# An AdaLN block with chunked attention and routed experts: routing and expert stage joined, gathers ahead of the scatter-adds, and the first norm's weight folded into the values

## What was changed

1. `stage_route` and `stage_experts` become one block, `stage_ffn`. POOL waits only for a new semaphore `slot_rows`, raised right after `slot_row` is written. SP issues the first weights behind the two logit loads. The logits, their work copy and the exponentials lie in the `rows` buffers.
2. POOL issues all 64 gathers first, then all adds. ADDED is 7, so 28 adds instead of 20, and PE sums 9 experts (36 marks instead of 44). The adds go in two halves: groups 0 and 1 of the seven experts in turn, then groups 2 and 3. Each group has its own semaphore, and an add waits for the landing of the add of the same group one expert before.
3. SP loads the rows of group n when that group's adds have landed, not when all have.
4. The values are scaled: rho = sqrt(pf^2 + eps) per channel, made in setup (a DVE square, an ACT root). In the front a second ACT instruction multiplies `v_pad` by rho in place, behind a wait for the first one's write; it raises `silu_v`, for which POOL and DVE wait, while the PSUM bank is freed by the first one (`v_raw`). Since o is linear in v, o comes out scaled by rho, so the back sums plain squares (the multiply by `pf_sq` goes), and `Wo` is scaled by pf * norm_o_w / rho.

```diff
 stage_setup, ACT:
+            act.wait_ge(norm_squared, 1)
+            act.activation(g.rho[:, :], g.w_norm[:, 2:3], ACT.Sqrt, bias=g.eps_ln[:, :]).then_inc(rho_ready, 1)
             act.wait_ge(row_ready, 1)
 stage_setup, DVE:
             dve.wait_ge(w_in, 16 * len(weights))
+            dve.tensor_tensor(g.w_norm[:, 2:3], g.w_norm[:, 0:1], g.w_norm[:, 0:1], ALU.mult).then_inc(norm_squared, 1)
...
-            then(dve.tensor_tensor(g.w_norm[:, 2:3], g.w_norm[:, 0:1], g.w_norm[:, 1:2], ALU.mult))
+            dve.wait_ge(rho_ready, 1)
+            then(dve.reciprocal(g.w_norm[:, 2:3], g.rho[:, :]))
+            then(dve.tensor_tensor(g.w_norm[:, 2:3], g.w_norm[:, 2:3], g.w_norm[:, 0:1], ALU.mult))
+            then(dve.tensor_tensor(g.w_norm[:, 2:3], g.w_norm[:, 2:3], g.w_norm[:, 1:2], ALU.mult))
             then(dve.tensor_scalar(g.Wo[:, :], g.Wo[:, :], g.w_norm[:, 2:3], None, ALU.mult))
-            then(dve.tensor_tensor(g.pf_sq[:, :], g.pf_sq[:, :], g.pf_sq[:, :], ALU.mult))
-            then(dve.tensor_scalar(g.pf_sq[:, :], g.pf_sq[:, :], RMS_EPS, None, ALU.add))
 stage_front, ACT:
-                    act.activation(v_pad[t % 2][:, :, FIR_S - 1:], by_seq(ps_p[bank["v", t]][:, :]), ACT.Silu).then_inc(s["silu_v"], 1)
+                    act.activation(v_pad[t % 2][:, :, FIR_S - 1:], by_seq(ps_p[bank["v", t]][:, :]), ACT.Silu).then_inc(s["v_raw"], 1)
+                    need(act, s["v_raw"], t)
+                    act.activation(v_pad[t % 2][:, :, FIR_S - 1:], v_pad[t % 2][:, :, FIR_S - 1:], ACT.Copy, scale=g.rho[:, :]).then_inc(s["silu_v"], 1)
 stage_back, DVE:
                     need(dve, s["sq_ready"], t)
-                    dve.tensor_tensor(heads(sq), heads(sq), g.pf_sq[:, :].unsqueeze(1).broadcast_to([P, NI, DH]), ALU.mult).then_inc(s["sums_step"], 1)
-                    need(dve, s["sums_step"], t)
                     dve.tensor_reduce(sums[:, :], heads(sq), AXX, ALU.add).then_inc(s["sums_ready"], 1)
...
-ADDED = 5
+ADDED = 7
 stage_ffn, SP:
+            def load_rows(n):
+                sp.wait_ge(added[n], 16 * ADDED)
+                for q in range(NQ):
+                    sp.dma_start(rows[n % 2][:, q, :, :], batch_rows(n, q)).then_inc(rows_in[n % 2], 16)
...
-            sp.wait_ge(s["added"], 16 * NGR * ADDED)
             for n in range(2):
-                for q in range(NQ):
-                    sp.dma_start(rows[n][:, q, :, :], batch_rows(n, q)).then_inc(rows_in[n], 16)
+                load_rows(n)
             for n in range(NGR):
                 for q in range(NQ):
                     need(sp, s["sum_added"], NQ * n + q)
                     sp.dma_start(batch_rows(n, q), rows[n % 2][:, q, :, :]).then_inc(rows_out[n % 2], 16)
                 if n + 2 < NGR:
                     sp.wait_ge(rows_out[n % 2], 16 * NQ)
-                    for q in range(NQ):
-                        sp.dma_start(rows[n % 2][:, q, :, :], batch_rows(n + 2, q)).then_inc(rows_in[n % 2], 16)
+                    load_rows(n + 2)
 stage_ffn, POOL:
-            def add(t):
-                need(pool, s["added"], t - 1, 16 * NGR)
-                need(pool, s["y_done"], t)
-                for n in range(NGR):
-                    pool.indirect_dma_start(flat_out, ...).then_inc(s["added"], 16)
+            def add(e, n):
+                need(pool, s["y_done"], e)
+                need(pool, added[n], e - 1, 16)
+                pool.indirect_dma_start(flat_out, ...).then_inc(added[n], 16)
+            pool.wait_ge(s["slot_rows"], 1)
             for t in range(E):
                 gather(t)
-                if t >= 5 and t % 2 == 1 and (t - 5) // 2 < ADDED:
-                    add((t - 5) // 2)
-            for t in range((E - 4) // 2, ADDED):
-                add(t)
+            for half in range(2):
+                for e in range(ADDED):
+                    for n in range(2):
+                        add(e, 2 * half + n)
 stage_ffn, DVE (the route's list, now ahead of the experts' list in one block):
             then(dve.tensor_copy(g.slot_row[:, :, :].rearrange("p e (t b) -> p t b e", t=2), ...))
+            dve.engine_nop().then_inc(s["slot_rows"], 1)
```

More of the change, by code:

```diff
@@ L1407, in stage_experts @@
         rows = [k.sb(f"rows{u}", [P, NQ, S // P, D]) for u in range(2)]
+        lg, work = rows[0][:, 0:2, :, :].rearrange("p t c d -> p t (c d)"), rows[0][:, 2:4, :, :].rearrange("p t c d -> p t (c d)")
+        junk = rows[1][:, 0:2, :, :].rearrange("p t c d -> p t (c d)")
+        best = k.sb("best", [P, 2, CAP])
+        at = k.sb("at", [P, 2, CAP], U32)
+        atf = k.sb("atf", [P, 2, CAP])
+        neg, tot, rest = k.sb("neg", [P, 2]), k.sb("tot", [P, 2]), k.sb("rest", [P, 2])
+        turned = k.sb("turned", [P, 2, CAP])
         ps_x, ps_y = k.ps("pe_x"), k.ps("pe_y")
@@ L1429, in _ @@
         def _(sp):
+            def load_rows(n):
+                sp.wait_ge(added[n], 16 * ADDED)
+                for q in range(NQ):
+                    sp.dma_start(rows[n % 2][:, q, :, :], batch_rows(n, q)).then_inc(rows_in[n % 2], 16)
+            for t in range(2):
+                sp.dma_start(lg[:, t, :], a.route[8 * t:8 * t + 8].rearrange("b e s -> (b e) s")).then_inc(s["route_in"], 16)
             for t in range(E):
@@ L1527, in _ @@
         def _(act):
+            act.wait_ge(s["neg_ready"], 1)
+            for t in range(2):
+                act.activation(junk[:, t, :], lg[:, t, :], ACT.Exp, bias=neg[:, t:t + 1], accum_out=tot[:, t:t + 1])
+            for t in range(2):
+                last = act.activation(best[:, t, :], best[:, t, :], ACT.Exp, bias=neg[:, t:t + 1])
+            last.then_inc(s["exp_ready"], 1)
             for t in range(E):
@@ L1558, in weigh, with then @@
                 last.then_inc(s["y_done"], 1)
+            done = 0
+            def then(*ins):
+                nonlocal done
+                done += len(ins)
+                for x in ins:
+                    x.then_inc(s["route_step"], 1)
+                dve.wait_ge(s["route_step"], done)
+            dve.wait_ge(s["route_in"], 32)
+            for r in range(CAP // 8):
+                cols = slice(8 * r, 8 * r + 8)
+                src = [(lg if r == 0 else work)[:, t, :] for t in range(2)]
+                then(*[dve.max(best[:, t, cols], src[t]) for t in range(2)])
+                then(*[dve.max_index(at[:, t, cols], best[:, t, cols], src[t]) for t in range(2)])
+                if r < CAP // 8 - 1:
+                    then(*[dve.match_replace(work[:, t, :], best[:, t, cols], src[t], -3.0e38) for t in range(2)])
@@ new lines, in _ @@
+            then(dve.tensor_scalar(neg[:, :], best[:, :, 0], -1.0, None, ALU.mult))
+            dve.engine_nop().then_inc(s["neg_ready"], 1)
+            then(dve.tensor_copy(atf[:, :, :], at[:, :, :]))
+            then(*[dve.tensor_scalar(atf[:, t, :], atf[:, t, :], g.row_base[:, t:t + 1], None, ALU.add) for t in range(2)])
+            then(*[dve.transpose(turned[:, t, :], atf[:, t, :]) for t in range(2)])
+            then(dve.tensor_copy(g.slot_row[:, :, :].rearrange("p e (t b) -> p t b e", t=2),
+                                 turned[:, :, :].rearrange("p t (b e) -> p t b e", b=2)))
@@ new lines, in _ @@
+            dve.engine_nop().then_inc(s["slot_rows"], 1)
+            then(dve.tensor_copy(atf[:, :, :], at[:, :, :]))
+            then(*[dve.transpose(turned[:, t, :], atf[:, t, :]) for t in range(2)])
+            then(dve.tensor_copy(g.slot_tok[:, :, :].rearrange("p e (t b) -> p t b e", t=2),
+                                 turned[:, :, :].rearrange("p t (b e) -> p t b e", b=2)))
+            dve.wait_ge(s["exp_ready"], 1)
+            then(dve.reciprocal(tot[:, :], tot[:, :]))
+            then(*[dve.tensor_scalar(best[:, t, :], best[:, t, :], tot[:, t:t + 1], None, ALU.mult) for t in range(2)])
@@ new lines, in _ @@
+            then(dve.reduce_sum(rest[:, :], best[:, :, :], AXX))
+            then(dve.tensor_scalar(rest[:, :], rest[:, :], 1e-9, None, ALU.add))
+            then(dve.reciprocal(rest[:, :], rest[:, :]))
+            then(*[dve.tensor_scalar(best[:, t, :], best[:, t, :], rest[:, t:t + 1], None, ALU.mult) for t in range(2)])
+            then(*[dve.transpose(turned[:, t, :], best[:, t, :]) for t in range(2)])
+            then(dve.tensor_copy(g.slot_w[:, :, :].rearrange("p e (t b) -> p t b e", t=2),
+                                 turned[:, :, :].rearrange("p t (b e) -> p t b e", b=2)))
```

94 lines of the change are left out of this document (13 added, 81 removed).

## The computation

```
h = layernorm(x) * (1 + ca) + sa
q, k, v = silu(causal_conv4(h @ Wq, Wk, Wv));  beta = sigmoid(h @ Wb)
delta   = delta rule over chunks of 32 tokens, 8 heads of 16 (linear in v)
o = w0 * fir3(v) + w1 * fir31(v) + w2 * delta + p * v      # gates w, p from h; also linear in v
o = rms(o, norm_pf_w);  o = rms(o, norm_o_w)               # rms(x, w) = x / sqrt(mean(x^2) + eps) * w
x = x + ga * (o @ Wo)
h = layernorm(x) * (1 + cb) + sb
for each sequence and each of 16 experts: softmax over the 512 tokens, the 32 best tokens,
    weights normalised over those 32
y = (silu(h[tok] @ w1[e]) * (h[tok] @ w2[e])) @ w3[e] * weight
out = x + gb * scatter_add(y at tok)
```

## The kernel as it stood

| | us |
|---|---|
| median of 3 runs | 1034.27 (1031.11 to 1034.35) |
| the profiled execution's own time | 1034.05 |
| its span | 1032.3 |
| PE busy | 816.8 (79%) |
| DVE busy | 776.1 (75%) |
| ACT busy | 457.4 (44%) |
| POOL busy | 131.3 (13%) |

### Profiler output for the unedited kernel

One profiled execution on the slowest core, in us unless ns is written; L12 is line 12 of the kernel. 1 busy time (PEld: TensorE's weight loads), 2 busy tenths in 40 slices (PEclk: granted clock), 3 DMA queues, 4 the chain that ended last, 5 costly groups with the idle time before them and its releaser, 6 DMA issues. The chain is left out here.

```text
span 1032.3 us, 43867 instructions
## 1 busy us (share of the span) xinstructions
PE 816.8 (79%) x19697; PEld 514.0 (50%) x19697; DVE 776.1 (75%) x1683; ACT 457.4 (44%) x868; POOL 131.3 (13%) x179
## 2 busy tenths in 40 slices
PE   3889999989899889999655566979887309686886
PEld 2344565555555555555555454545443105454586
DVE  7265998988989889999978449998988365554462
ACT  4687656556656556555310203556566311111100
POOL 2000000000000000000000000101111037777100
PEclk9999999999999899999976666988887858988999
DMA  3400111110110101010000029444453223444444
GB/s 114 72 32 22 33 40 34 41 50 29 50 35 30 39 29 40 24 40 30 30 14 14 24 65 307 123 116 117 108 131 61 56 64 93 94 90 92 110 125 126
DMA packets 95907, 70.77 MB, mean 69 GB/s; under 512 B 18232, under 2 KB 82408, under 8 KB 95720
## 3 DMA queue, kind: packets, MB, share of 16 engines
q1 hardware_dynamic: 88680, 61.41, 21.4%
q0 software_dynamic: 4928, 5.51, 2.9%
q10 hardware_dynamic: 2112, 1.05, 0.3%
HBM read 40.00 MB, written 27.93 MB: 66 GB/s over the span
## 5 line engine op out<-in xcount | busy, mean ns | idle before, releaser
L715 PE MATMUL ps_p<-hT,Wconv 128*128 128x512 f32 x384 | 191.7, 628 | 7.9 <-PEq L114 7.1
L823 DVE TENSOR_TENSOR f_L<-f_L,f_prod 128x60 f32<-128x60 f32 (+14 forms) x240 | 121.3, 505 | 8.3
L820 DVE TENSOR_TENSOR f_prod<-f_L 128x60 f32<-128x60 f32 (+14 forms) x240 | 118.7, 495 | 6.0
L715 PEld LDWEIGHTS ps_p<-hT,Wconv 128*128 128x128 f32 x384 | 69.4, 194 | 79.5 <-issue 73.8
L1455 POOL DMA_INDIRECT got<-xh_dram,slot_row x64 | 61.8, 966 | 54.1 <-POOLq L1309 34.9
L1532 ACT ACTIVATE act_g<-pe_g 128x512 f32<-128x512 f32 x32 | 17.4, 595 | 113.6 <-PE pe_g L1502 113.6
L1480 PE MATMUL pe_x<-ident,got 128*128 128x128 f32 x64 | 12.3, 325 | 59.9 <-DMA got<-xh_dram,slot_row 59.9
L529 POOL COPY f_v_pad<-f_v_pad 128x32 f32<-128x32 f32 x15 | 4.5, 297 | 395.2 <-ACT f_v_pad L616 395.2
L681 PE MATMUL ps_a<-f_TT,f_r 32*32 32x64 f32 x2048 | 39.6, 242 | 18.6 <-DVE f_r L851 9.9
L681 PEld LDWEIGHTS ps_a<-f_TT,f_r 32*32 32x32 f32 x2048 | 36.7, 123 | 28.1 <-issue 17.8
L1159 PE MATMUL b_ps_y<-b_v_rest,fir 32*32 32x64 f32 x768 | 42.3, 286 | 3.6 <-DMA b_v_rest<-v_tok_dram 3.6
(11 more groups left out here) (323 smaller groups left out, 2062.1 us busy)
## 6 DMA issues: line engine op xcount, KB each, us to landing
w<-in_L_ffn_w_dram SPq DMA_DIRECT2D x48, 128.0 KB, 2.4
s_tok_dram<-f_s_tok SPq DMA_DIRECT2D x16, 256.0 KB, 2.0
o_tok_dram<-f_o_tok SPq DMA_DIRECT2D x16, 256.0 KB, 2.1
b_s_in<-s_tok_dram SPq DMA_DIRECT2D x16, 256.0 KB, 2.9
b_o_in<-o_tok_dram SPq DMA_DIRECT2D x16, 256.0 KB, 3.5
b_x_in<-_attn_hidden_states_dram SPq DMA_DIRECT2D x64, 64.0 KB, 2.1
out_dram<-b_x SPq DMA_DIRECT2D x64, 64.0 KB, 1.8
xh_dram<-b_xh SPq DMA_DIRECT2D x64, 64.0 KB, 1.8
```

The source lines that it names most:

```text
L715: last = pe.matmul(ps[:, :], g.Wconv[:, which, tap, :], tokens(t, tap), start=(tap == 0), stop=(tap == TAPS - 1))
L820: dve.tensor_tensor(tmp, M[:, :, m + 1:, m:m + 1].broadcast_to([P, 2, rows, cols]), M[:, :, m:m + 1, 0:cols].broadcast_to([P, 2, rows, col ...
L823: dve.tensor_tensor(M[:, :, m + 1:, 0:cols], M[:, :, m + 1:, 0:cols], tmp, ALU.add).then_inc(s["solved"], 1)
```

## Timing with the edit

Change in run time: -2.8%.

The changed kernel took 1003.26 us, the median of 4 runs (1000.89 to 1008.26), and the kernel before 1032.69 beside it. The ratio is 0.9722, with a 95% interval from 0.9679 to 0.9766. The forecast was 999 us, within a range of 986 to 1012. The profiled execution took 1002.72 us for a span of 1000.9.

What follows compares the result with a forecast made beforehand. It took POOL's in-order gathers and adds to bound the expert stage, then PE's marks the end. Last stage −36.6, setup +0.2, front +2.2, back −0.7 make −34.9 from 1034.05: 999 us, range 986 to 1012.

Steps and rivals of the forecast that it cites:

- Part 1: Routing and experts in one block, gathers first: POOL starts 3.8 us earlier, expert 15's transposes come 34.8 us earlier.
- Part 2: Last stage, nine experts for PE, seven for adds: PE saves 7.1 us; stage ends at 995.7, 36.6 us less.
- Bounds for all waits together: POOL's adds waiting for the same group's previous landing: between 0 and 22.7 us in all, taken as 4 us.
- (3): Of the 4 us of add waits, 3 for two pitches of the second half at 5.4 us, beside rows traffic.
- rival A: Last stage: each add's pitch is its landing, 4.7 us; stage ends at 1005.0, kernel takes 1008 us; chance 0.16.
- The loads and stores: SP's queue at the end, from group 2's landing to group 3's rows being in: 14.8 us.
- The back's term, −0.7: Back: removing DVE's multiply gains only in the unit without a layer norm, −0.7 us (0 to −10.5).
- Rival C: Back: the removed multiply was on the path, 9.8 us more gain, kernel takes 989 us; chance 0.08.
- The front's term, +2.2: Front: ACT's added instruction per unit delays DVE's transpose of the values, +2.2 us in all (0 to 9.3).
- B: Front: ACT's added instruction is on the path in every unit, 9.6 us instead of 2.2, 1007 us; chance 0.09.
- E: Last stage: slower than before, from add landings of 6.5 us; at 7.0 the kernel takes 1041 us; chance 0.03.
- D: Last stage: POOL's adds and DVE's marks exclude each other, 9.6 us more, 1009 us; chance 0.06.

Runs made afterwards that it cites:

- the second reduction: Changed kernel with an additional reduction of the squares, into a tile nobody reads, where the back's multiply stood: 1004.56 us, ratio 0.9692 to the kernel before.
- the later timing: The changed kernel, unaltered, timed again at a later time: 1009.41 us (6 runs), ratio 0.9756 to the kernel before.
- six with the stores first: Changed kernel with ADDED = 6 and SP's stores of group 1 ahead of its loads of group 2: 999.34 us, later 994.95 beside 1009.41 for the changed kernel.
- the one with six adds: Changed kernel with ADDED = 6 (24 adds by POOL, 40 marks by PE): 995.80 us, ratio 0.9622 to the kernel before.

## Afterwards

### Why the prediction was right, and where its steps failed

The range held the time, and the direction and the new bound at the end were right. The steps of the last stage, each in us from the end of the write of `slot_row`, of the forecast and of the profiled execution:

| step | forecast | measured |
|---|---|---|
| first add (all gathers issued) | 81.6 | 81.0 |
| transposes of expert 15 | 92.5 | 92.3 |
| first sum | 106.9 | 106.8 |
| PE's sums done | 147.5 | 146.3 |
| group 2 landed, loads issued | 138.1 | 144.8 |
| rows of group 3 in | 152.9 | 160.7 |
| end | 159.1 | 167.2 |

1. **Part 1 was right** to 0.6 us in each step: POOL's list had been the bound, an expert costs PE 5.66 us, and the clock stayed at 1.00.
2. **Part 2 was right for PE** (8 marks of 0.893 us).
3. **The step that failed: "Bounds for all waits together: 0, and ... 22.7 us. I take 4 us."** It was 11.9, 3.7 in the first half and 8.2 in the second. I compared the landing's median of 3.4 with the two issues' 3.78 and saw room; what counts is the landing with the hand-over behind it, 4.1, and that was to be seen in no row of before, where no add waited for another. The second half lost 4 us more beside the rows traffic, about as I had taken (3). This is rival A, to which I had given 0.16, at a mean pitch of 4.3 us in the first half and 5.1 in the second: A's end for the stage, 1005.0 − 836.6 = 168.4, is what the runs show (167.2 to 170.2 in the four profiles with this stage unchanged).
4. **The loads and stores** behind it took 15.9 instead of 14.8, and the tail 6.5 instead of 6.2. That the end would wait for the load and not for PE was right.
5. **The back's term, −0.7, was mis-sized** by 6.8: 7.5 us were won between the first and the last square. "POOL doesn't start earlier for it" was true, and it finished earlier all the same, by 0.35 us in each of 15 units, 5.2 us. With the unit without a layer norm this makes 5.9 of the 7.5; the other 1.6 isn't traced. Rival C would have won 10 us by DVE's time, and the second reduction shows that this isn't the mechanism.
6. **The front's term, +2.2, was about right in its sum, not in its price.** The added activation took 0.725 us, where I had bounded it by 0.58 to 0.60, the time of activations that read PSUM and not SBUF. PE's last transposes of `f_xh` in the front start at 370.29 for 368.00. The first square was 3.5 us later in the profiled execution. In the eleven profiles of kernels with scaled values it lies between 621.2 and 629.1, in the two without them at 620.8 and 622.7, so that 2.2 and 3.5 can't be told apart there.
7. **Rivals.** B and E did not come. D is refuted: with all 28 adds in the stretch that holds 20 of the marks and PE's sums, an add took 1599 ns for 1585, where D's 9.6 us would have put some 340 ns on each.

So the forecast came near by errors of opposite sign, 8.1 us too little in the last stage and 4.7 too much ahead of it: that it was met to 4 us is luck in part. What was 3.0 us less ahead of the stage is +3.5 in the front, −7.5 in the back and +1.0 behind the last square, and this last hangs on the clock, as shown below. In the later timing, 1009.41, the error of the stage was left: in its profile `slot_row` is written at 837.58, near the 838.3 of the forecast, and the stage took 169.8.

### What to carry to other kernels

Where a chain of DMAs waits for the landing of its own predecessor, the pitch is the landing plus the hand-over to the next issue (0.75 us here), and it is worth counting how many issues stand between two links: two were too few, and three and four nearly did without waits as long as no rows traffic ran beside them. When the bound goes to another engine, give work back until both end together: here seven adds left PE without work for 14 us before the last additions, and six with the stores first was 1.4% better. When an instruction that DVE waits behind anyway is removed, look also at what it holds up on the engine that DVE waits for.

### What the runs showed of the hardware

**The clock at the end of the back decides 3 us.** From the last square to the write of `slot_row` it took 40.4 us in the kernel before, 41.5 in the profiled execution of the changed one, and 44.3 to 44.6 in the other ten profiles of kernels with scaled values. The changed kernel's two profiles show it (busy time by stretches, the stretch before and the tail itself, first the fast tail, then the slow one):

```profile
785.00:803.00 18.00, 13.33 (x86) 6.02 (x86) 11.20 (x32) 11.46 (x19) 2.37 (x4) 0.81 0.31 63
803.00:812.00 9.00, 4.85 (x13) 1.24 (x12) 0.85 (x2) 3.90 (x8) 0.15 (x1) 1.00 0.18 36
```

```profile
786.00:804.00 18.00, 16.21 (x86) 6.59 (x86) 11.17 (x31) 11.41 (x19) 2.52 (x4) 0.62 0.31 63
804.00:816.00 12.00, 7.88 (x12) 1.66 (x12) 0.86 (x2) 3.89 (x8) 0.01 (x1) 0.63 0.14 27
```

With as many matmuls in the 18 us ahead of the tail (86), the granted clock was 0.81 in one and 0.62 in the other; in the tail it was 1.00, all at 2.4 GHz, and 0.63, mostly at 1.2 GHz. The router's matmuls are on the path there: its last pair on `b_hT` takes 1.13 and 2.08 us, and DVE waits 10.3 and 13.4 us for the logits. Both profiles are of one and the same kernel. Ten of the eleven profiles of kernels with scaled values have the slow tail, which gives back 3 of the 7.5 us that the back had won. What in the back decides it is open: the two kernels with the multiply had the fast tail, but these are two profiles only.

**The front differs from execution to execution by as much.** Its instruction lists are the same in the kernel with a second reduction and in the one with six adds, and the first square was at 628.1 and 621.2. The clock of the front's last stretch, 0.68 and 0.79 in 500 to 590, explains little of these 7 us: 5.1 of them had come before, at the last activation of the values, 486.0 and 480.9, with a clock of 0.98 and 1.00 in 370 to 480. Their cause isn't shown. 7 us are as much as single executions of the changed kernel differ by (1000.89 to 1008.26).
